# Sixteen-head attention on one core: turned outputs behind the selectors, another bank for the maxima, and spreads in pairs

## The chip, the cores and the metric

The kernel runs on one core of a Trainium2 chip. The metric is the device time of one execution in microseconds. Three runs of the kernel before took 1970.56, 1975.47 and 1978.23 us; the median is 1975.47.

## The reference, cut to what matters

Four layers, each an attention over a context and a feed-forward part, on x of 32 batches x 128 tokens x 128 features. Three places have attention with 16 heads of 8 features:

```
X2:  x = x + attention(layernorm(x), ctx)        # 120 keys, a mask over keys
F2:  h = ln1(y) + self_attention(ln1(y))         # 128 keys, no mask; y = layernorm(x)
X3:  x = x + attention(layernorm(x), ctx)        # 120 keys, a mask over pairs

attention(q, kv):
    Q, K, V = q @ Wq.T + bq, kv @ Wk.T + bk, kv @ Wv.T + bv      # in 16 heads of 8
    scores  = Q @ K.T / sqrt(8)                                   # (X3: not scaled)
    scores  = where(mask, -large, scores)
    return (softmax(scores) @ V) @ Wo.T + bo
```

## The kernel before, in words

`program` (L2460) runs ten parts one after the other. `many_heads` (L1645) is called three times: X2 (L2468, mask "keys"), F2 (L2469, own keys) and X3 (L2471, mask "pairs"). The trace calls the tiles of X2 and X3 both X_..., those of F2 F_....

A slot treats 4 batches (QUAD) in 8 steps (STEPS); 8 slots attend. A step treats one batch and 8 of its 16 heads. While a slot attends to its batches, the same slot projects the next four (`slot.project`; the last slot has nothing to project and issues two `keep_warm` matmuls in a step instead).

Head layout. Features lie on partitions, 8 to a head. Each product of Q and K is computed with fp16 halves (a high and a low part); a "spread" matmul (L2086) with constant 0/1 weights copies the 8 features of a head four times into a block of 32 rows, so that the scores matmul over 32 rows adds all products of halves. The weights `spread` come with `small`. Before, spread g contracts all 128 feature rows and takes the heads g, 4+g, 8+g, 12+g to the four row blocks. A score matmul (L2159) reads one block of 32 rows: row block j, group g. The eight heads of a step t are two row blocks, given by `slot.rows(t, i)`: blocks 0 and 1 for t = 0, 3, 4, 7 and 2 and 3 for t = 1, 2, 5, 6.

The stages of a step t on TensorE, in the order of the program before: the result of a batch (L2099, L2102, odd t), the LEAD item, the turn of the outputs of step t-4 (two transposes, L2113), the turn of a finished batch's outputs (L2118, even t), the turn of the maxima of t-1 (L2124, a matmul with the identity over all 128 rows), in X3 the mask of the turned scores (L2131, two of 512 columns), the mask of the scores (X2: L2147, two one-row matmuls of 480 columns in two row groups; X3: L2153, two of 480 columns over all rows), the scores of t (L2159, eight), the turned scores of t-2 (L2172, eight), the selectors that subtract the maxima (L2178, eight), the values of t-3 (L2197, sixteen with 32 columns of weights) and the TRAIL item. Each waits for the semaphore that its input and its bank need.

Items are the projection of the next slot: X_T (turn of the normed x), QUERIES, KEYS, VALUES, and the eight spreads Q[0..3], K[0..3]. LEAD items go to the bank SIDE, TRAIL items to PROJ. `taken` names the semaphore that says that the item before in that bank was read. ScalarE reads X_T, the high parts of QUERIES and KEYS (L1858) and the spreads (L1862), VectorE makes the low parts (L1941) and V (L1947).

VectorE in step t: low parts of the item of t-1, reciprocals and outputs of t-4 (L1963, L1965), sum into x (L1973, odd t), maxima of t (L1978), their high and low bf16 parts (L1985, L1987), statistics, norms, V. ScalarE in step t: outT (L1872), negT (L1874), LEAD item, exp of t-2 (L1882, L1885), OT of t-3 (L1890), TRAIL item.

Banks: scores in banks 0 and 1, turned scores in 2 and 3, OT_BANK (4) holds the values' results, OUT_TURNED and NEG_TURNED, TAIL (5) holds O_TURNED and RESULT, SIDE is 6 and PROJ is 7. A bank is not read by one engine while another writes it, so whoever writes into one waits for its last reader: the values wait for `negT_made` (t-1), the outputs' turn for `out_made` of the step before.

`later_loads` (L263) is issued by SP at the start of the first experts' part (L654).

Of the kernel before, what the change touches and what calls it, by code (L numbers as in the profile page):

```python
# [18 lines left out]
QUAD = 4  # L19
# [59 lines left out]
class Core:  # L79


    def __init__(self, nc, ctx, ins, outs):
# [25 lines left out]
        self.results = nc.dram_tensor("results", (2 * B * S, D), F32).ap()  # L108
        self.rest_in = ctx.enter_context(nc.semaphore("rest_in"))
# [153 lines left out]
def later_loads(c, eng):  # L263
# [9 lines left out]
    eng.dma_start(c.w3_in[:, 2, :], c.ins["L3_ffn_w_down"]).then_inc(c.w3_sem, 16)  # L273
    eng.dma_start(c.raw_by_key[:, :], c.ins["mask2"].rearrange("o (b k) -> k (o b)", k=KEYS), allow_slow_non_contiguous=True
# [1370 lines left out]
def many_heads(c, n, own, mask):  # L1645
# [11 lines left out]
    with ExitStack() as ctx:  # L1657
# [39 lines left out]
        if own:  # L1697
            LEAD = (None, None, None, Q[0], Q[2], K[0], K[2], K[3])
            TRAIL = (X_T, QUERIES, KEYS_, VALUES, Q[1], Q[3], K[1], None)
        else:  # L1700
            LEAD = (None, None, K[0], K[1], K[2], K[3], Q[2], None)
            TRAIL = (KEYS_, X_T, QUERIES, VALUES, Q[0], Q[1], Q[3], None)
        ORDER = [item for pair in zip(LEAD, TRAIL) for item in pair if item]
# [5 lines left out]
        IN_SIDE, IN_PROJ = [item for item in LEAD if item], [item for item in TRAIL if item]  # L1709
# [29 lines left out]
        OUT_TURNED, NEG_TURNED = OT_BANK[:, 2 * S:3 * S], OT_BANK[:, 3 * S:4 * S]  # L1739
# [97 lines left out]
        def _(act):  # L1837
# [26 lines left out]
            def run(slot):  # L1864
                for t in range(slot.steps):
                    b, turned = slot.batch(t, 6), slot.runs(t - 1)
                    if turned:
                        act.wait_ge(neg_turned.sem, slot.at(neg_turned, t - 1))
                    if b is not None:
                        act.wait_ge(out_turned.sem, slot.at(out_turned, b))  # L1870
                        act.wait_ge(o_done.sem, slot.at(o_done, b - 2))
                        nc.scalar.activation(outT[:, b % 2, :], OUT_TURNED, ACT.Copy).then_inc(outT_made.sem, 1)  # L1872
                    if turned:
                        nc.scalar.activation(negT[:, (t - 1) % 2, :], NEG_TURNED, ACT.Copy).then_inc(negT_made.sem, 1)  # L1874
# [12 lines left out]
                    if slot.runs(u):  # L1887
                        act.wait_ge(pv_done.sem, slot.at(pv_done, u))
                        act.wait_ge(o_turned.sem, slot.at(o_turned, u - 2))
                        nc.scalar.activation(OT[:, u % 2, :], OT_BANK[:, 0:2 * S], ACT.Copy).then_inc(oT_made.sem, 1)  # L1890
                    item_read(slot, slot.trail(t))
# [19 lines left out]
        def _(dve):  # L1911
# [40 lines left out]
            def run(slot):  # L1952
                for t in range(slot.steps):
                    if t >= 1:
                        low_parts(slot, slot.trail(t - 1))
                    u = t - 4
                    if slot.runs(u):
                        b, half = u // 2, slot.rows(u, 0)[0] // 2
                        dve.wait_ge(o_turned.sem, slot.at(o_turned, u))
                        if u % 2 == 0:  # L1960
                            dve.wait_ge(out_turned.sem, slot.at(out_turned, b - 2))
                        by_head = O_TURNED.rearrange("q (h w) -> q h w", h=HALF)
                        nc.vector.reciprocal(rcp[:, u % 2, :], by_head[:, :, DH]).then_inc(inverted.sem, 1)  # L1963
                        dve.wait_ge(inverted.sem, slot.at(inverted, u))
                        nc.vector.tensor_tensor(out[:, b % 2, half * HALF:(half + 1) * HALF, :], by_head[:, :, 0:DH],  # L1965
                                                rcp[:, u % 2, :].unsqueeze(2).broadcast_to([S, HALF, DH]), ALU.mult
                                                ).then_inc(out_made.sem, 1)
                    done = slot.batch(t, 7)
                    if done is not None:
# [81 lines left out]
        def _(pe):  # L2051
            for t in (projected, neg_turned, pv_done, o_turned, out_turned, o_done):
                pe.sem_inc(t.sem, t.credit)
            def item_made(slot, item):

                s, dst = slot.s, place_of(item, slot)
                if slot is not FIRST:
# [3 lines left out]
                    elif s > 1:  # L2061
                        pe.wait_ge(*taken(bank[-1], s - 1))
# [496 lines left out]
```

## Time and profile before

| | |
|---|---|
| median of three runs | 1975.47 us (1970.56 to 1978.23) |
| the profiled execution | 1966.78 us |
| its span, first to last instruction | 1965.0 us |
| TensorE busy | 1564.3 us (80%) |
| VectorE busy | 1476.6 us (75%) |
| ScalarE busy | 1191.9 us (61%) |
| GpSimd busy | 148.8 us (8%) |
| maxima of X2 and X3 (L1978) | 128 of 1157 ns, 45.9 us idle before |
| maxima of F2 (L1978) | 64 of 1217 ns, 1.0 us idle before |

Busy time is the union of an engine's instructions. A matmul's duration has its way through the array in it, so groups of matmuls that follow each other overlap in the list; what a group costs TensorE is the distance from its first start to the next group's. "idle before" is the time that an engine stood still ahead of a group, with what released it.

### The profile page before, as it was taken

Reading aid. Unit: us, or ns where it says so; the run is one execution under the profiler, and the core shown is the slowest. Engines: PE = TensorE matmul, PEld = TensorE weight load, DVE = VectorE, ACT = ScalarE, POOL = GpSimd, SP = SyncE. Lnnn points to the kernel's source line nnn. Section 1 sums busy time; section 2 is a strip of 40 time slices with the busy share of each in tenths; the row PEclk is TensorE's granted clock in tenths of the full one; section 3 lists DMA queues with packets and bytes.
Section 4 is the critical chain, followed back from the end, with each engine's and each line's share of the span. In section 5 each row is a group of like instructions: output and inputs, shape, how many; then the busy total and the mean of one; then the engine's idle time right before and its main releaser. Section 6 shows DMA issues by size and latency. Waiting matters only on the chain. (4 is left out here: it accounts for less than half of the span.)

```text
span 1965.0 us, 47525 instructions
## 1 busy us (share of the span) xinstructions
PE 1564.3 (80%) x17091; PEld 1013.5 (52%) x17098; DVE 1476.6 (75%) x3615; ACT 1191.9 (61%) x2318; POOL 148.8 (8%) x164
## 2 busy tenths in 40 slices
PE   6779999999999755078999899973199569999465
PEld 4546666666665532035666466653088436665233
DVE  6778777787787668877777689966299676666678
ACT  4565555555555538847777587752089556665376
POOL 0000000000000000000000000006656400000000
PEclk9879999999999868589999899985599889999755
DMA  7249600000000200000012000001122310000000
GB/s 281 50 99 200 95 0 0 0 0 0 0 0 0 76 6 1 0 7 17 13 30 71 1 3 3 2 2 44 60 65 78 106 44 12 7 12 2 1 12 32
DMA packets 74972, 70.26 MB, mean 36 GB/s; under 512 B 8672, under 2 KB 65890, under 8 KB 74411
## 3 DMA queue, kind: packets, MB, share of 16 engines
q1 hardware_dynamic: 70063, 57.47, 12.0%
q0 software_dynamic: 4544, 8.47, 1.3%
q8 instruction: 113, 1.85, 0.4%
q10 hardware_dynamic: 192, 1.98, 0.2%
q14 instruction: 60, 0.49, 0.1%
HBM read 40.16 MB, written 28.66 MB: 35 GB/s over the span
## 5 line engine op out<-in xcount | busy, mean ns | idle before, releaser
L917 PE MATMUL banks<-E_XT,arena 128*128 (+1 forms) x1536 | 374.5, 380 | 7.8 <-ACTq L837 7.8
L847 ACT ACTIVATE E_H<-E_h 128x512 f16<-128x512 f32 x256 | 161.3, 630 | 225.0 <-DVE E_h L875 225.0
L875 DVE SCALAR_TENSOR_TENSOR E_h<-banks,E_act_out 128x512 f32<-128x512 f32 x256 | 176.3, 689 | 108.5 <-ACT E_act_out L856 104.4
L937 PEld LDWEIGHTS banks<-arena,E_H 128*128 128x128 f16 x3072 | 186.7, 98 | 76.2 <-DVE E_H L881 30.8
L937 PE MATMUL banks<-arena,E_H 128*128 128x128 f16 x3072 | 213.4, 219 | 8.3 <-DVE E_H L881 8.3
L917 PEld LDWEIGHTS banks<-E_XT,arena 128*128 128x128 f16 x1536 | 140.0, 98 | 130.3 <-ACTq L837 7.9
L1978 DVE TENSOR_REDUCE X_neg_max<-banks 128x8 f32<-128x960 f32 x128 | 148.0, 1157 | 45.9 <-PE banks L2159 45.6
L881 DVE SCALAR_TENSOR_TENSOR E_H<-E_h,E_H 128x512 f16<-128x512 f32 x256 | 174.4, 681 | 0.0
L856 ACT ACTIVATE E_act_out<-banks 128x512 f32<-128x512 f32 x256 | 148.4, 580 | 0.0
L1885 ACT ACTIVATE X_PT<-banks 120x1024 f32<-120x1024 f32 x64 | 65.6, 1025 | 56.1 <-PE banks L2178 56.0
L1631 PE MATMUL banks<-wide,G_WT_down 128*128 128x512 f32 x48 | 23.6, 633 | 80.2 <-DVE wide L1586 80.2
L1071 POOL DMA_INDIRECT results<-wide,E_xt x78 | 80.7, 1035 | 60.7 <-ACT wide L1133 40.6
L2197 PE MATMUL banks<-X_PT,X_V 120*32 120x128 f32 x2048 | 82.5, 279 | 2.3 <-ACT X_negT L1874 1.3
L1882 ACT ACTIVATE X_PT<-banks,X_shut_by_key 120x1024 f32<-120x1024 f32 x64 | 71.4, 1115 | 17.7 <-PE banks L2178 15.6
L1978 DVE TENSOR_REDUCE F_neg_max<-banks 128x8 f32<-128x1024 f32 x64 | 77.9, 1217 | 1.0 <-PE banks L2159 0.9
L2086 PE MATMUL banks<-X_halves,small 128*128 128x480 f16 (+1 forms) x256 | 71.8, 379 | 3.7 <-DVE X_halves L1941 3.6
L899 DVE SCALAR_TENSOR_TENSOR X<-banks,E_tmp,X 128x128 f32 (+1 forms) x256 | 71.7, 342 | 1.1 <-PE banks L937 1.1
L1885 ACT ACTIVATE F_PT<-banks 128x1024 f32<-128x1024 f32 x64 | 65.9, 1030 | 7.8 <-PE banks L2178 7.6
L2113 PE MATMUL banks<-small,X_OT 128*128 128x128 f32 x256 | 53.9, 292 | 17.5 <-ACT X_OT L1890 16.8
L2217 PE MATMUL banks<-ident 128*128 128x512 bf16 x108 | 35.6, 432 | 36.4 <-PEq L144 36.4
L1117 ACT ACTIVATE E_g<-banks,small 128x256 f32<-128x256 f32 x156 | 61.8, 500 | 0.0
L1329 PE MATMUL banks<-E_H,arena 128*128 128x256 f16 x468 | 58.8, 274 | 2.5 <-DVE E_H L1249 0.9
(412 smaller groups left out, 3566.0 us busy)
## 6 DMA issues: line engine op xcount, KB each, us to landing
by_expert<-wide SPq DMA_DIRECT2D x1, 16770.0 KB, 95.5
E_xt<-by_expert SPq DMA_DIRECT2D x39, 130.0 KB, 2.2
wide<-results SPq DMA_DIRECT2D x8, 512.0 KB, 4.8
L_ctxT<-in_ctxT SPq DMA_DIRECT2D x16, 240.0 KB, 3.1
X_ctxT<-in_ctxT SPq DMA_DIRECT2D x16, 240.0 KB, 2.6
X<-in_x SPq DMA_DIRECT2D x4, 512.0 KB, 4.8
arena<-in_L_ffn_w_gate SPq DMA_DIRECT2D x8, 256.0 KB, 3.6
arena<-in_L_ffn_w_up SPq DMA_DIRECT2D x8, 256.0 KB, 4.0
```

The source lines that it names most:

```text
L847: nc.scalar.activation(H[:, u % 2, 0, :], h[:, u % 2, :], ACT.Copy, scale=H_UP).then_inc(h_high.sem, 1)
L856: nc.scalar.activation(act_out[:, t % 2, :], c.bank[t % 2][:, :], ACT.Silu, scale=1 / (X_UP * W_UP)).then_inc(acted.sem, 1)
L875: nc.vector.scalar_tensor_tensor(out=h[:, t % 2, :], in0=c.bank[2 + t % 2][:, :], scalar=1 / (X_UP * W_UP), in1=act_out[:, t % 2, :], op0= ...
L881: nc.vector.scalar_tensor_tensor(out=H[:, u % 2, 1, :], in0=h[:, u % 2, :], scalar=H_UP, in1=H[:, u % 2, 0, :], op0=ALU.mult, op1=ALU.subtract
L899: last = nc.vector.scalar_tensor_tensor(out=Xb, in0=c.bank[6 + e % 2][:, b * D:(b + 1) * D], scalar=factor[:, bass.ds(first + b, 1), e % E ...
L917: last = nc.tensor.matmul(bank[:, :], W[:, e, w_part, at:at + 128], XT[:, x_part, bass.ds(turn.i * TOK, TOK)], start=(k == 0), stop=(k == 2))
L937: last = nc.tensor.matmul(c.bank[6 + e % 2][:, b * D:(b + 1) * D], H[:, u % 2, h_part, b * S:(b + 1) * S], W[:, e % E, w_part, D_COLS + f ...
L1071: nc.gpsimd.indirect_dma_start(c.results, bass.IndirectOffsetOnAxis(xt[:, t % XBUF, k, D:D + 1].bitcast(I32), 0), y[:, t % 2, k, :], None, ...
L1885: nc.scalar.activation(PT[:, u % 2, :], ST_BANKS[0:NK, :], ACT.Exp).then_inc(exped.sem, 1)
L1978: nc.vector.tensor_reduce(neg_max[:, :], by_head.rearrange("q i (g k) -> q i g k", g=GROUPS), AX.X, ALU.max, negate=True).then_inc(maxed.s ...
L2086: last = nc.tensor.matmul(dst[:, 0:width], spread[:, 2 * k + half, g, :], halves[:, k, half, 0:width], start=(half == 0), stop=(half == 1))
L2197: last = nc.tensor.matmul(OT_BANK[32 * g:32 * g + 32, i * S:(i + 1) * S], V[:, slot.place(u), b, GROUPS * slot.rows(u, i)[0] + g, :], PT[: ...
```

## The change

1. Spreads. The weights are laid out anew by sixteen DMAs on SP's queue at the end of `later_loads`: spread g now takes the neighbouring heads 4g to 4g+3 to the four row blocks, and reads only the 32 feature rows that hold them. Two items are made at a time, their halves in turn, in different row groups and banks. V and the outputs are indexed in the new order.
2. The items' plan. MADE names what TensorE makes at the end of each step: QUERIES, KEYS, (Q0, Q1), (Q2, Q3), VALUES, (K0, K1), (K2, K3), nothing. X_T is made at the start of step 0. LEAD and TRAIL now say only when ScalarE reads an item.
3. The order of TensorE in a step: X_T (t = 0), scores of t, maxima's turn of t-1, mask of the turned scores, turned scores and selectors of t-2, result, outputs' turn of t-4, the batch's outputs' turn, values of t-3, items.
4. NEG_TURNED moves from OT_BANK to TAIL. The maxima's turn now waits also for `negT_made` (t-2), `out_made` (t-5) and `added`; result and outputs' turn for `negT_made` (t-1); the values no longer for `negT_made`, but for `outT_made`.
5. VectorE does maxima and parts ahead of outputs and sum. ScalarE makes outT behind OT.
6. Before the first slot all four K spreads are made together, the Q spreads in pairs.

The diff, cut to its core:

```diff
+    at, width = SMALL["spread"]
+    part = lambda ap: ap.rearrange("d (w g j x) -> d w g j x", w=4, g=GROUPS, j=GROUPS)
+    for g in range(GROUPS):
+        rows = slice(32 * g, 32 * g + 32)
+        for w in range(4):
+            eng.dma_start(part(c.w("spread"))[rows, w, g, :, :], part(c.ins["small"][:, at:at + width])[rows, w, :, g, :]
+                          ).then_inc(c.spread_in, 16)
...
+        MADE = ((QUERIES,), (KEYS_,), (Q[0], Q[1]), (Q[2], Q[3]), (VALUES,), (K[0], K[1]), (K[2], K[3]), ())
+        LEAD = (X_T, None, None, Q[1], Q[3], None, K[1], K[3])
+        TRAIL = (QUERIES, KEYS_, Q[0], Q[2], VALUES, K[0], K[2], None)
+        IN_SIDE, IN_PROJ = [X_T, KEYS_, Q[0], Q[2], K[0], K[2]], [QUERIES, Q[1], Q[3], VALUES, K[1], K[3]]
...
-        OUT_TURNED, NEG_TURNED = OT_BANK[:, 2 * S:3 * S], OT_BANK[:, 3 * S:4 * S]
+        OUT_TURNED, NEG_TURNED = OT_BANK[:, 2 * S:3 * S], TAIL[:, 3 * S:4 * S]
...
+            def spread_made(slot, items):
...
+                for half in range(2):
+                    for item in items:
+                        g = item[1]
+                        rows = slice(32 * g, 32 * g + 32)
+                        last = nc.tensor.matmul(place_of(item, slot)[:, 0:width], spread[rows, 2 * k + half, g, :],
+                                                halves[rows, k, half, 0:width], start=(half == 0), stop=(half == 1))
+                        if half == 1:
+                            last.then_inc(projected.sem, 1)
...
                         last.then_inc(scored.sem, 1)
+                    if slot.runs(t - 1):
+                        pe.wait_ge(low_part.sem, slot.at(low_part, t - 1))
+                        if slot.runs(t - 2):
+                            pe.wait_ge(negT_made.sem, slot.at(negT_made, t - 2))
+                        if slot.runs(t - 5):
+                            pe.wait_ge(out_made.sem, slot.at(out_made, t - 5))
+                        if slot.batch(t - 1, 7) is not None:
+                            pe.wait_ge(added.sem, slot.at(added, slot.batch(t - 1, 7)))
+                        nc.tensor.matmul(NEG_TURNED, neg_parts[:, :, :].rearrange("q f w -> q (f w)"), c.ident16[:, :],
+                                         start=True, stop=True, skip_group_check=True).then_inc(neg_turned.sem, 1)
...
                         last.then_inc(shifted_down.sem, 1)
...
+                    u = t - 4
+                    if slot.runs(u):
+                        pe.wait_ge(oT_made.sem, slot.at(oT_made, u))
+                        if slot.runs(t - 1):
+                            pe.wait_ge(negT_made.sem, slot.at(negT_made, t - 1))
...
-                        if slot.runs(t - 1):
-                            pe.wait_ge(negT_made.sem, slot.at(negT_made, t - 1))
-                        elif slot.batch(t, 6) is not None:
-                            pe.wait_ge(outT_made.sem, slot.at(outT_made, slot.batch(t, 6)))
+                        if slot.batch(t - 1, 6) is not None:
+                            pe.wait_ge(outT_made.sem, slot.at(outT_made, slot.batch(t - 1, 6)))
```

## Rows read from the trace of the kernel before

**Rows 1.** Windows of X2, F2 and X3: busy time of each engine, granted clock.

```profile
core 0: us, PE busy (x) PEld busy (x) DVE busy (x) ACT busy (x) POOL busy (x), PEclk, DMA share, GB/s
...
889.00:1091.00 202.00, 190.67 (x3216) 123.93 (x3212) 152.13 (x423) 151.40 (x300) 0.00 (x0) 0.98 0.10 31
...
1111.00:1307.00 196.00, 180.72 (x3103) 116.33 (x3101) 169.09 (x489) 148.37 (x306) 0.00 (x0) 0.97 0.01 2
1588.00:1830.00 242.00, 229.78 (x3338) 141.51 (x3338) 160.64 (x434) 149.50 (x305) 0.00 (x0) 1.00 0.03 9
```

**Rows 2.** The maxima of X2, F2, X3: ns min/median/max, first and last start us.

```profile
L1978 DVE TENSOR_REDUCE X_neg_max<-banks x64: 1147/1158/1159, 889.4 to 1085.1; 128x8 f32<-128x960 f32 x64
...
L1978 DVE TENSOR_REDUCE F_neg_max<-banks x64: 1212/1216/1226, 1115.2 to 1301.2; 128x8 f32<-128x1024 f32 x64
...
L1978 DVE TENSOR_REDUCE X_neg_max<-banks x64: 1157/1158/1160, 1594.7 to 1824.3; 128x8 f32<-128x960 f32 x64
```

**Rows 3.** Waits of weight loads in X2: us in total, times, longest.

```profile
PEld banks L2113 <- ACT X_OT L1890: 21.1, 36, 1.2
```

**Rows 4.** TensorE in X3, in order of time: start us, us, what.

```profile
1702.77 0.44 PE L2113 MATMUL banks<-small,X_OT 128*128 128x128 f32 x2
1703.05 0.27 PE L2118 MATMUL banks<-small,X_out 128*128 128x128 f32 x1
...
1703.21 0.59 PE L2131 MATMUL banks<-ident,wide 128*120 128x512 bf16 x2
1703.64 0.57 PE L2153 MATMUL banks<-wide,ident 128*128 128x480 bf16 x2
1704.14 0.23 PE L2159 MATMUL banks<-X_KS,X_QS 32*128 32x120 f16 x2
...
1704.44 0.39 PE L2178 MATMUL banks<-X_negT,selector 32*120 32x128 bf16 x8
1704.75 0.65 PE L2197 MATMUL banks<-X_PT,X_V 120*32 120x128 f32 x16
1705.33 0.60 PE L2086 MATMUL banks<-X_halves,small 128*128 128x512 f16 x2
1705.77 0.38 PE L2099 MATMUL banks<-small,X_outT 128*128 128x128 f32 x2
```

**Rows 5.** TensorE in X2, in order of time.

```profile
961.22 0.23 PE L2124 MATMUL banks<-ident,X_neg_parts 128*128 128x128 bf16 x1
961.39 0.37 PE L2147 MATMUL banks<-wide,ones 1*128 1x480 bf16 x2
961.60 0.21 PE L2159 MATMUL banks<-X_KS,X_QS 32*128 32x120 f16 x2
961.61 0.27 PE L2172 MATMUL banks<-X_QS,X_KS 32*120 32x128 f16 x2
```

**Rows 6.** TensorE in the first step of X2.

```profile
888.72 0.37 PE L2159 MATMUL banks<-X_KS,X_QS 32*128 32x120 f16 x8
889.02 1.07 PE L2075 MATMUL banks<-X_ctxT,small 128*128 128x480 f32 x2
```

**Rows 7.** TensorE in X3: QUERIES and what follows them.

```profile
1689.98 1.13 PE L2075 MATMUL banks<-X_xnT,small 128*128 128x512 f32 x2
1690.94 0.38 PE L2099 MATMUL banks<-small,X_outT 128*128 128x128 f32 x2
```

**Rows 8.** VectorE in X2, in order of time, with idle time and its releaser.

```profile
967.53 0.72 DVE L1941 SCALAR_TENSOR_TENSOR X_halves<-banks,small,X_halves 128x480 f16<-128x480 f32 x1 [0.89 <-ACT X_halves L1858]
968.16 0.20 DVE L1963 RECIPROCAL X_rcp<-banks 128x8 f32<-128x8 f32 x1
...
968.73 1.15 DVE L1978 TENSOR_REDUCE X_neg_max<-banks 128x8 f32<-128x960 f32 x1
969.99 0.18 DVE L1985 CAST X_neg_parts<-X_neg_max 128x32 bf16<-128x32 f32 x1
...
970.31 0.29 DVE L1991 BATCH_NORM_STATS2 stats<-X 128x6 f32<-128x128 f32 x1
```

**Rows 9.** The last DMA issue of `later_loads` on SP's queue.

```profile
82.15 0.49 SPq L274 DMA_DIRECT2D raw_by_key<-in_mask  x1
```

More of the change, by code:

```diff
@@ L1708, in many_heads @@
         NTH_WHOLE = {item: k for k, item in enumerate(WHOLE_ORDER)}
-        IN_SIDE, IN_PROJ = [item for item in LEAD if item], [item for item in TRAIL if item]
         ITEMS = len(ORDER)
@@ L1955, in run @@
                         low_parts(slot, slot.trail(t - 1))
[L1956 to L1969, printed above, removed]
-                        X, stats6 = c.X[:, slot.turn * QUAD + done, :], c.stats6[:, slot.turn * QUAD + done, :]
-                        dve.wait_ge(o_done.sem, slot.at(o_done, done))
-                        h = c.inner[:, slot.turn * QUAD + done, :] if own else X
-                        nc.vector.tensor_tensor(h, normed_once[:, slot.place(done), done % QUAD, :] if own else X, RESULT, ALU.add
-                                                ).then_inc(added.sem, 1)
                     if slot.runs(t):
@@ L2075, in item_made @@
                     last = nc.tensor.matmul(dst[:, 0:width], c.w(n + w), src[:, :], start=True, stop=True)
-                elif item == VALUES:
+                else:
                     for b in range(QUAD):
@@ L2079, in item_made @@
                                                 c.w(n + "_wv"), start=True, stop=True)
-                else:
-                    k, g, width = (0, item[1], TOK) if item in Q else (1, item[1], QUAD * NK)
-                    pe.wait_ge(low_made.sem, low_made.at(s, nth_whole(KEYS_ if k else QUERIES, slot)))
-                    if slot is FIRST and item == Q[1]:
-                        pe.wait_ge(v_made.sem, v_made.at(0, 0))
-                    for half in range(2):
-                        last = nc.tensor.matmul(dst[:, 0:width], spread[:, 2 * k + half, g, :], halves[:, k, half, 0:width],
-                                                start=(half == 0), stop=(half == 1))
                 last.then_inc(projected.sem, 1)
@@ L2126, in run @@
-                    u = t - 2
-                    if mask == "pairs" and slot.runs(u):
-                        pe.wait_ge(exped.sem, slot.at(exped, u - 1))
-                        at = (slot.turn * QUAD + u // 2) * NK
-                        for i in range(2):
-                            nc.tensor.matmul(ST_BANKS[0:NK, i * 512:(i + 1) * 512].rearrange("k (g q) -> k g q", g=GROUPS),
-                                             shut[:, at:at + NK], c.ident16[:, :].unsqueeze(1).broadcast_to([S, GROUPS, S]),
-                                             start=True, stop=False, skip_group_check=True)
+                    if slot.project and t == 0:
+                        item_made(slot, X_T)
@@ L2208, in _ @@
             keep_warm(c, PROJ, 8)
-            for item in FIRST_ORDER:
+            for item in (X_T, KEYS_, QUERIES, VALUES):
                 item_made(FIRST, item)
+            spread_made(FIRST, K)
+            for pair in (Q[0:2], Q[2:4]):
+                spread_made(FIRST, pair)
             slots(run)
```

143 lines of the change are left out of this document (87 added, 56 removed).

## Prediction

> **What bounds the kernel now.** The change touches only the three sixteen-head layers X2, F2 and X3. I read them in this order: the windows of the three layers, the maxima (one for each of 64 steps), the waits of the weight loads, and then one step of each engine in time. The windows [rows 1] show TensorE busy for 191 of 202 us, 181 of 196 and 230 of 242, at a granted clock of 0.97 or more of the 2.4 GHz level; VectorE has more to do in F2 (169 us) than in X2 or X3. The first and the last maximum [rows 2] give the step: 195.7/63 = 3.11 us in X2, 186.0/63 = 2.95 in F2, 229.6/63 = 3.64 in X3. A slot of 8 steps is thus 24.9, 23.6 and 29.1 us.
>
> The waits [rows 3] say what TensorE lacks: the turn of the outputs (L2113) stands ahead of the scores and waits for ScalarE's copy OT; X2 loses 21 us there. But a step of X3 in order of time [rows 4] is nearly without holes: what sets the end there is the sum of TensorE's work. So I cost every edit by the distance from one group's start to the next group's start, which leaves the pipelined tail out.
>
> Before, from such distances: outputs' turn 0.28 (1702.77 to 1703.05), mask of the turned scores 0.43, mask of the scores 0.50, scores and turned scores together 0.30 (1704.14 to 1704.44), selectors 0.31, values 0.58, one spread 0.44 (1705.33 to 1705.77) [rows 4]. A slot has eight spreads. Two prices hide in these. First, the masks' two matmuls have 512 and 480 columns, 0.43 and 0.40 us at 2.4 GHz; the second, which is followed by a 32-row matmul, takes 0.50. Going **from a full matmul to a 32-row one costs 0.10 us**; the same 0.10 stands between the maxima's turn and the mask row in X2 (0.17 from 961.22 to 961.39, against the 0.06 that is left where a full matmul follows, by its 128 columns) [rows 4, 5]. Second, sixteen matmuls of 120 or 128 columns, 16 x 0.052 = 0.83 us if alone, take 0.30: scores of step t stand in one half of the row groups, turned scores of t-2 in the other, and the latter start (961.61) right beside the first scores (961.60), before the remaining scores that the program has ahead of them [rows 5]. **Four row groups run at once.** In the first step of a layer the eight scores are alone and take 0.30 until a full matmul starts (888.72 to 889.02) [rows 6]: two at once, and a switch.
>
> **The change, part by part.**
>
> (a) Spreads in pairs. A spread now reads the 32 rows of its own group, and two of them in different row groups and banks (SIDE and PROJ) alternate. The nearest row is the mask row of X2: two 480-column matmuls in two row groups, 961.39 to 961.60, 0.21 us for both [rows 5]. So a pair costs two halves of 0.22, 0.44 us, instead of 0.88. Bounds: 0.44 and, not side by side, 0.88. I take 0.44: 4 pairs x 7 slots x 0.44 = 12.3 us less in each layer.
>
> (b) The maxima's turn (a full 128-row matmul) now stands between scores and turned scores. They can't share the four row groups any more: 0.30 (alone, with the switch) + 0.22 (eight turned scores, two at once, 4 x 0.055) instead of 0.30 together is +0.22 us, 64 times: +14.1 us in each layer. That alone eats (a). In X3 the mask of the turned scores (full) now stands right before 32-row ones: 0.10 more in each step, +6.4.
>
> (c) The outputs' turn now stands right before the values (a matmul with 32 columns of weights). No row shows a full matmul ahead of those. Bounds 0 and 0.10 by the switch of [rows 4]; I take 0.06, since the turn's last 0.06 (0.28 for two transposes, of which the bare pair is 0.22) is part of it: +3.8 in each layer.
>
> (d) Four times in a slot a full item (or, in X3, a pair before the full mask) now stands next to the other kind, at 0.10: 4 x 7 x 0.10 = +2.8 in each layer.
>
> (e) Three of the four pairs are in row groups that the next step's scores don't use (Q2 and Q3 before step 4, K0 and K1 before 6, K2 and K3 before 7). As the turned scores do in [rows 5], mask row and scores can run beside the pair: 3 x 7 x 0.41 = -8.6 in X2, scores alone 3 x 7 x 0.20 = -4.2 in F2, nothing in X3, whose mask is full. Bounds: nothing, or all; I take all.
>
> TensorE's work: X2 -12.3+14.1+3.8+2.8-8.6 = -0.2; F2 +4.2; X3 -12.3+14.1+6.4+3.8+2.8 = +14.8.
>
> (f) The waits that go. OT(t-4) is made in the step before and is now asked for 1.2 us later, so the wait of [rows 3] ends. What is late next? The maxima's turn now waits for out_made(t-5) and added, which VectorE makes behind its maxima. From the start of a reduction VectorE needs 1.26 (968.73 to 969.99), 0.32 for the two parts, and 0.57 for outputs and sum (968.16 to 968.73), so 2.15 us with its last instruction's end at 2.3, and 2.05 where there is no sum [rows 8]. Queued behind that wait are turned scores, selectors, outputs and values; ScalarE's exp waits for them. Usually the reduction begins 0.65 us after the step and the wait has 2.7 or more until the next scores are done: no stall. In steps 1 and 2, where VectorE has first the low parts (0.72 us, after a wait of 0.89 for ScalarE [rows 8]), the reduction begins at 1.6; I work out, step by step with these distances, stalls of 0.2 (scores of step 3 for maxed) and 0.4 (its maxima's turn), and 0.3 after step 6: 0.9 us a slot in X2. How much is stalled now: the distances of a step of X2 are 0.17 (maxima's turn), 0.21, 0.30, 0.31, 0.58 and 0.28, 1.85 in all, 14.8 a slot; eight spreads are 3.5, QUERIES 0.96 [rows 7], and by that KEYS and VALUES as much and X_T half, 3.4 together; the result and its turn, 0.4 in each second step, are an estimate from the outputs' turn, 1.6. That is 23.3 of 24.9: 1.6 stalled, after 0.9. X3 has 0.63 for its full masks and 0.06 instead of 0.17 more in each step, 28.2 of 29.1, about 1.0 stalled, after about none, since its longer step covers the 1.6 in steps 1 and 2. X2: 8 x -0.65 = -5. X3: 8 x -1.0 = -8.
>
> (g) F2 is VectorE's. It is busy for 169 us [rows 1], 21.1 a slot, and a step has pauses between instructions that hang on each other, 0.10 behind the reduction (968.73 + 1.15 to 969.99) and some 0.05 more [rows 8], 1.2 a slot: 22.3. Now X_T and QUERIES are both made in step 0: QUERIES alone hold TensorE 0.96 us (1689.98 to 1690.94 [rows 7]), TensorE's step 0 is 3.5 us against 2.0 of VectorE, and VectorE then waits 1.4 us for the high part of QUERIES, and 0.3 for VALUES. 22.3+1.7 = 24.0 against 23.6 us now: 8 x 0.4 = +3. TensorE's +4.2 lies beside that.
>
> (h) ScalarE: outT moves behind OT, 0.3 us of an engine with free time; nothing. Q1, Q3, K1 and K3 are read a step later, but each before its bank is asked for. SP: sixteen DMA issues of 0.49 us at 82 us [rows 9], 8 us more on a queue that then has nothing until the block's end near 120; the first reader is at 880. Nothing; without that cover, 8 us. The first turns: the pairs of Q come 0.2 us earlier in each layer, -0.5 in all. VectorE's outputs in another order of the same 64 elements: nothing.
>
> Sum: X2 -0.2-5 = -5; F2 +3; X3 +14.8-8 = +7; start -0.5: **+4 us**. The profiled execution took 1966.8 us with its span of 1965.0, the median of three is 1975.5, 0.4% more; the difference is the same on either, so I forecast 1975.5+4, **1979 us**.
>
> The Trainium skill, "TensorEngine Tiling (Array Packing)", Key Properties, says that changing the tiling mode drains TensorE; that speaks against this change, which adds four changes of mode to a step, and the trace agrees at 0.10 us each [rows 4]. By that rule (c) would be 0.10 and the sum +9. The Trainium skill, "TensorE: Matmul & The Clock Gate", Part 3, says that matmuls start in strict program order; the trace differs, since turned scores start before scores that stand ahead of them [rows 5]. By that rule a pair would cover only its last half, 0.2 us in X2, and the sum would be +8.
>
> **Rivals.**
> - Faster: a matmul of all rows behind small ones doesn't drain, and the values follow for nothing. For it: the 0.30 of [rows 6] was measured once a layer, at a start. Then (b) loses 0.10 a step in X2 and X3 (-12.8) and (c) falls (-7.6): 1979-20 = 1959 us. Chance 0.26.
> - Slower: the maxima's turn waits for VectorE's outputs in more steps than 3 and 7. It decides where outputs and sum come later than the scores of the next step, that is where the reduction begins over 1 us after the step's start. VectorE then pushes its lateness through the slot: 0.5 us more in two steps of each of 24 slots, 24 us in all, or no cover by the pairs (+8.6 in X2) with half of that (+12): 1979+22 = 2001 us. For it: VectorE's waits before the low parts, 0.89 us at 967.53 [rows 8], stay. Against: TensorE's step is longer than VectorE's in X2 and X3. Chance 0.25.
> - The change doesn't do what it says: the pairs run one after the other. Then TensorE gets 12.3 us more in X2 and X3 and loses the cover in X2: 1979+33 = 2012 us. Against: [rows 5]. Chance 0.07.
>
> **How the numbers follow.** My case, gain and loss cancel, has 0.42 and its own range of 1965 to 1985. A measurement of this kernel tells about 0.5%, 10 us, from no change. Faster 0.26, within 0.5% 0.42, slower 0.32. Each side has more in it than 1 in 10, so the range takes both rivals in: 1956 to 2003 us; the last rival lies outside.
>
> **What the profile after would show.** Pairs: the group of spreads with 32 rows, two starts within some ns, 0.44 us a pair. (b): scores' first start to the maxima's turn 0.30, turned scores to selectors 0.22, no interleaving of the two. (c): distance from the outputs' turn to the values. (f): no wait of L2113 for OT; waits of the maxima's turn for out_made at two or three places a slot. Slots of 24.2, 24.0 and 30.1 us by the starts of the maxima. Wrong would be: an X3 that is shorter than before, an X2 that is longer, or an F2 below 23.6.

## The result, and the profile after

The changed kernel is slower: 2025.72 us (median of four runs, 2021.13 to 2035.9), against 1974.63 (1970.56 to 1978.23) for the kernel before. The ratio is 1.0269, with a 95% interval of 1.024 to 1.0298: about 51 us more, where 4 were forecast, and outside the range. The profiled execution took 2035.9 us with a span of 2034.1; the four runs follow the granted clock (2021.13 at 0.872, 2022.47 at 0.871, 2028.96 at 0.866, 2035.9 at 0.861), so the profile shows the longest of them. The span is 69.1 us longer than before. Two experiments below had one run each in a slower state (2056.97 us in experiment 3, 2072.92 in experiment 8); nothing here rests on those two.

The windows of the changed kernel's three layers, with each layer's start apart (they answer to [rows 1]):

```profile
core 0: us, PE busy (x) PEld busy (x) DVE busy (x) ACT busy (x) POOL busy (x), PEclk, DMA share, GB/s
884.00:888.00 4.00, 1.05 (x8) 0.17 (x8) 2.67 (x6) 1.92 (x5) 0.00 (x0) 0.80 0.24 61
888.00:963.00 75.00, 71.76 (x766) 43.87 (x767) 41.33 (x107) 41.34 (x78) 0.00 (x0) 0.58 0.03 8
963.00:1110.00 147.00, 143.51 (x2360) 92.68 (x2360) 112.59 (x309) 108.59 (x218) 0.00 (x0) 1.00 0.13 38
...
1136.00:1194.00 58.00, 51.37 (x568) 29.24 (x566) 36.76 (x95) 35.74 (x67) 0.00 (x0) 0.65 0.01 1
1194.00:1352.00 158.00, 150.09 (x2441) 93.41 (x2435) 132.86 (x382) 114.96 (x235) 0.00 (x0) 0.98 0.01 2
...
1645.00:1893.00 248.00, 244.03 (x3240) 134.31 (x3232) 154.96 (x415) 152.08 (x295) 0.00 (x0) 0.99 0.03 8
```

The first 75 us of X2 in the kernel before:

```profile
888.00:963.00 75.00, 70.05 (x1123) 44.53 (x1123) 56.82 (x153) 56.49 (x110) 0.00 (x0) 0.95 0.04 12
```

Two things are to be seen. X2 starts at a granted clock of 0.58, where before had 0.95: in the same 75 us TensorE issues 766 matmuls instead of 1123. From 963 us on the clock is full, and the layer takes longer all the same, as X3 does at 0.99.

The maxima of the three layers (answering to [rows 2]):

```profile
L1966 DVE TENSOR_REDUCE X_neg_max<-banks x64: 1147/1158/1159, 891.2 to 1109.2; 128x8 f32<-128x960 f32 x64
...
L1966 DVE TENSOR_REDUCE F_neg_max<-banks x64: 1210/1218/1226, 1140.9 to 1351.7; 128x8 f32<-128x1024 f32 x64
...
L1966 DVE TENSOR_REDUCE X_neg_max<-banks x64: 1148/1158/1159, 1649.7 to 1892.7; 128x8 f32<-128x960 f32 x64
```

First to last: 218.0, 210.8 and 243.0 us, against 195.7, 186.0 and 229.6. That is 22.3 + 24.8 + 13.4 = 60.5 of the 69.1; the other 8.6 lie before, between and behind the layers. To tell the steps' own length from the clock, take one slot at full clock, from the maximum of a step to that of the same step in the next slot. Maxima of the changed kernel in X2, F2 and X3:

```profile
1008.50 1.16 DVE L1966 TENSOR_REDUCE X_neg_max<-banks 128x8 f32<-128x960 f32 x1 [0.17 <-PE banks L2146]
...
1033.97 1.16 DVE L1966 TENSOR_REDUCE X_neg_max<-banks 128x8 f32<-128x960 f32 x1 [0.17 <-PE banks L2146]
...
1240.70 1.22 DVE L1966 TENSOR_REDUCE F_neg_max<-banks 128x8 f32<-128x1024 f32 x1
...
1266.08 1.21 DVE L1966 TENSOR_REDUCE F_neg_max<-banks 128x8 f32<-128x1024 f32 x1
...
1740.48 1.16 DVE L1966 TENSOR_REDUCE X_neg_max<-banks 128x8 f32<-128x960 f32 x1 [0.89 <-PE banks L2146]
...
1772.19 1.16 DVE L1966 TENSOR_REDUCE X_neg_max<-banks 128x8 f32<-128x960 f32 x1 [0.90 <-PE banks L2146]
```

25.47, 25.38 and 31.71 us. The same two maxima of X3 in the kernel before:

```profile
1693.46 1.16 DVE L1978 TENSOR_REDUCE X_neg_max<-banks 128x8 f32<-128x960 f32 x1 [0.28 <-PE banks L2159]
...
1723.04 1.16 DVE L1978 TENSOR_REDUCE X_neg_max<-banks 128x8 f32<-128x960 f32 x1 [0.28 <-PE banks L2159]
```

29.58 us. In this way every kernel here gets three slots at full clock; a layer has 7 with items and one without. "Layer" is the time from the first to the last maximum in the profiled execution, and the last two columns are the ratio of the times to the kernel before:

| us | slot X2 | slot F2 | slot X3 | layer X2 | layer F2 | layer X3 | median against before | 95% |
|---|---|---|---|---|---|---|---|---|
| before | 24.96 | 23.61 | 29.58 | 195.7 | 186.0 | 229.6 | | |
| the change | 25.47 | 25.38 | 31.71 | 218.0 | 210.8 | 243.0 | 1.0269 | 1.024 to 1.0298 |
| e1_order_back | 24.33 | 23.70 | 28.89 | 200.2 | 188.8 | 225.5 | 1.0029 | 1.0013 to 1.0045 |
| e2_full_rows | 27.90 | 26.65 | 32.96 | 220.9 | 205.5 | 250.7 | 1.034 | 1.0323 to 1.0358 |
| e3_first_scores | 25.47 | 25.39 | 31.71 | 207.4 | 211.9 | 245.7 | 1.0376 | 1.0309 to 1.0443 |
| e4_maxima_last | 24.06 | 24.17 | 30.11 | 196.7 | 195.5 | 238.7 | 1.0095 | 1.0065 to 1.0124 |
| e5_warm | 25.47 | 25.39 | 31.71 | 204.3 | 200.8 | 246.9 | 1.0275 | 1.0242 to 1.0307 |
| e6_order_back_warm | 24.33 | 23.7 | 28.89 | 197.1 | 186.8 | 226.3 | 1.0008 | 0.999 to 1.0026 |
| e8_before_warm | 24.96 | 23.61 | 29.59 | 201.4 | 185.9 | 229.7 | 0.9994 | 0.9978 to 1.0011 |
| e9_maxima_ahead | 25.70 | 25.57 | 29.96 | 209.6 | 210.8 | 235.2 | 1.0223 | 1.0164 to 1.0283 |
| e10_order_back_first | 24.33 | 23.7 | 28.89 | 195.9 | 188.2 | 228.0 | 0.9991 | 0.9974 to 1.0009 |

At full clock the change thus costs 7 x 0.51 = 3.6 us in X2, 7 x 1.77 = 12.4 in F2 and 13.4 in X3, 29 us in all. Beyond it X2 has 22.3 - 3.6 = 18.7 us and F2 24.8 - 12.4 = 12.4 us. Of these, 18.2 lie in X2's first two slots (33.25 and 36.54 us) and 11.4 in F2's first three; the other 1.5 are in the last slots. In those first slots the records show 64.9 us at the 1.2 GHz level in X2 from 886.4 on, and 47.7 us in three stretches in F2; before had 6.8 and 10.2.

What TensorE does in one slot at full clock, X2, F2 and X3, before:

```profile
1014.90:1039.86 24.96, 23.94 (x416) 15.81 (x412) 19.56 (x55) 19.52 (x39) 0.00 (x0) 1.00 0.52 157
1235.58:1259.19 23.61, 22.36 (x392) 14.66 (x392) 21.38 (x65) 18.63 (x39) 0.00 (x0) 1.00 0.01 3
1741.05:1770.63 29.58, 28.70 (x432) 18.13 (x429) 20.08 (x56) 18.93 (x39) 0.00 (x0) 1.00 0.04 10
```

and with the change:

```profile
1037.44:1062.91 25.47, 24.77 (x409) 16.20 (x408) 19.95 (x55) 19.51 (x39) 0.00 (x0) 1.00 0.30 99
1281.60:1306.99 25.39, 23.90 (x393) 14.99 (x392) 21.93 (x63) 19.14 (x39) 0.00 (x0) 1.00 0.01 3
1803.89:1835.61 31.72, 31.72 (x426) 17.67 (x426) 20.20 (x56) 20.07 (x39) 0.00 (x0) 1.00 0.03 9
```

TensorE is busy 0.83, 1.54 and 3.02 us longer in a slot. Its idle time goes from 1.02 to 0.70 us in X2, from 1.25 to 1.49 in F2 and from 0.88 to nothing in X3.

One step of X3 on TensorE (answering to [rows 4]): start, duration, group.

```profile
1751.03 0.60 PE L2088 MATMUL banks<-X_halves,small 32*128 32x512 f16 x4
1751.57 0.58 PE L2140 MATMUL banks<-wide,ident 128*128 128x480 bf16 x2
1752.08 0.38 PE L2146 MATMUL banks<-X_KS,X_QS 32*128 32x120 f16 x8
1752.39 0.23 PE L2158 MATMUL banks<-ident,X_neg_parts 128*128 128x128 bf16 x1
1752.46 0.59 PE L2165 MATMUL banks<-ident,wide 128*120 128x512 bf16 x2
1752.98 0.43 PE L2177 MATMUL banks<-X_QS,X_KS 32*120 32x128 f16 x8
1753.26 0.39 PE L2183 MATMUL banks<-X_negT,selector 32*120 32x128 bf16 x8
1753.57 0.49 PE L2195 MATMUL banks<-small,X_outT 128*128 128x128 f32 x2
1753.99 0.23 PE L2198 MATMUL banks<-X_bo_parts,ones 3*128 3x128 bf16 x1
1754.15 0.44 PE L2209 MATMUL banks<-small,X_OT 128*128 128x128 f32 x2
1754.52 0.65 PE L2229 MATMUL banks<-X_PT,X_V 120*32 120x128 f32 x16
1755.09 0.60 PE L2088 MATMUL banks<-X_halves,small 32*128 32x512 f16 x4
```

No group waits for another engine: the step is the sum of TensorE's distances. From scores to maxima's turn 0.31, maxima's turn to mask 0.07, mask to turned scores 0.52, these to selectors 0.28: the parts of (b), without any interleaving of scores and turned scores. Scores and turned scores thus take 0.59 us instead of 0.30 together. The outputs' turn to the values takes 0.37, the pair 0.54.

### The profile page after: what moved, and what is told of

Same layout as the page of the kernel before. It is cut to its first block and busy times, and to the rows that moved or that the text cites. A ratio compares the mean times of both kernels' runs of the same rounds, so it can differ in the third digit from the quotient of the medians.

```text
span 2034.1 us, 48106 instructions
## 1 busy us (share of the span) xinstructions
PE 1648.3 (81%) x17098; PEld 1037.3 (51%) x17098; DVE 1484.8 (73%) x3615; ACT 1205.4 (59%) x2318; POOL 149.3 (7%) x164
## 5 line engine op out<-in xcount | busy, mean ns | idle before, releaser
L2229 PE MATMUL banks<-X_PT,X_V 120*32 120x128 f32 x2048 | 86.8, 290 | 0.0
L1874 ACT ACTIVATE X_negT<-banks 128x128 bf16<-128x128 f32 x128 | 35.8, 279 | 62.5 <-PE banks L2158 62.4
L1890 ACT ACTIVATE X_OT<-banks 128x256 f32<-128x256 f32 x128 | 49.3, 385 | 33.2 <-PE banks L2229 33.1
L2229 PEld LDWEIGHTS banks<-X_PT,X_V 120*32 120x32 f32 x2048 | 50.3, 113 | 23.2 <-issue 21.7
```

Source lines behind the costliest of these rows:

```text
L2229: last = nc.tensor.matmul(OT_BANK[32 * g:32 * g + 32, i * S:(i + 1) * S], V[:, slot.place(u), b, GROUPS * g + slot.rows(u, i)[0], :], PT[: ...
```

## The experiments

Four theories. **A**: the order in a step costs TensorE's time at full clock; the maxima's turn between scores and turned scores is most of it. **B**: the pairs don't give what (a) says. **C**: the clock falls because of the way the first slot starts. **D**: the new waits for VectorE set F2's pace. The theories in the recorded expectations are lettered run by run. Where an edit is an order of stages, it is shown in words.

**1. Pairs and the items' plan alone, everything else in the order of before.** e1_order_back.

```diff
-  X_T, scores, maxima's turn, mask, turned scores, selectors, result, outputs' turn, values, items
+  result, X_T, outputs' turn, batch's turn, maxima's turn, masks, scores, turned scores, selectors, values, items
-  NEG_TURNED = TAIL[:, 3 * S:4 * S]       # VectorE: maxima ahead of outputs; ScalarE: OT ahead of outT
+  NEG_TURNED = OT_BANK[:, 3 * S:4 * S]    # VectorE: outputs ahead of maxima; ScalarE: outT ahead of negT
```

> The changed kernel with the order of before on all engines (outputs' turn and maxima's turn ahead of the scores, maxima in the values' bank, VectorE's outputs ahead of its maxima, outT with negT), but with the spreads in pairs and the new plan of items. Theory A (the order costs TensorE: more changes between full and small matmuls, and scores and turned scores no longer side by side): the slots at full clock fall from 25.5, 25.4 and 31.7 us in X2, F2 and X3 to about 23.8, 24.0 and 28.2, and the time from 2026 us to 1960 to 1985, less than before or equal, since the pairs save TensorE 1.4 us or more a slot. Theory B (the new plan of items, with X_T and QUERIES both in step 0, or the pairs make it slower): slots stay at 25 and 31 us and the time above 2010 us.

1976.73 us against 1970.77, 1.0029 (1.0013 to 1.0045). By the table the slots fall by 1.14, 1.68 and 2.82 us against the change: the order, with the bank and the two engines' orders that go with it, costs that, and against the kernel before the pairs leave 0.63 and 0.69 us a slot in X2 and X3 and nothing in F2. (F2's later slots are 24.05.) The F2 slot also tests (g): this run has X_T and QUERIES in step 0 as the change has, VectorE waits there for the high part of QUERIES seven times, 6.9 us in all, and the slot is 0.09 us longer than before. So the plan of the items alone costs F2 next to nothing. In the layers the gain is lost again at the starts: X2 is 4.5 us longer than before, though its slots are shorter.

**2. The change with spreads over 128 rows, one after the other.** e2_full_rows. The weights are laid out beforehand, so the sixteen DMAs and the wait for them are gone too.

```diff
-  place_of(item, slot)[:, 0:width], spread[rows, 2 * k + half, g, :], halves[rows, k, half, 0:width]
+  place_of(item, slot)[:, 0:width], spread[:, 2 * k + half, g, :], halves[:, k, half, 0:width]
-  spread[(p // 32 * GROUPS + g) * DH + p % DH, which, g, p] = stands
+  spread[(g * GROUPS + p // 32) * DH + p % DH, which, g, p] = stands
```

> The changed kernel with spreads that contract all 128 rows (zeros in the other rows, weights laid out beforehand, no DMAs for them), in the same order and pairs, so that two of a pair can't run side by side. If pairs run side by side and cover scores, as theory A has it: a pair takes 0.88 instead of 0.44 to 0.52 us, the slot of X3 rises from 31.7 to about 33.2 and that of X2 from 25.5 to about 27.5, the time by 25 to 40 us to 2050 to 2066. If the pairs gain nothing (theory B), 2026 within 8 us. If the sixteen DMAs cost something, it would be faster.

2038.02 us, 1.034 (1.0323 to 1.0358). The slots are 2.43, 1.27 and 1.25 us longer than with pairs. That refutes B. The slots are near those expected, the time is not (2050 to 2066 us): this kernel loses less in its first slots. Three pairs of X2 run beside mask row and scores, as (e) had it; TensorE in X2 of the changed kernel shows it:

```profile
1049.84 0.39 PE L2088 MATMUL banks<-X_halves,small 32*128 32x512 f16 x2
1049.86 0.37 PE L2134 MATMUL banks<-wide,ones 1*128 1x480 bf16 x2
1050.07 0.38 PE L2088 MATMUL banks<-X_halves,small 32*128 32x512 f16 x1
...
1050.13 0.32 PE L2146 MATMUL banks<-X_KS,X_QS 32*128 32x120 f16 x6
```

This run also separates clock from order. Its mean clock is 0.885, that of before (0.886), and yet it takes 67 us more than before. Its slots account for 7 x 2.94 + 7 x 3.04 + 21.1 = 63 of them. All four of its runs have a clock of 0.884 to 0.889; the change's four have 0.861 to 0.872, and 22 of its 51 us lie outside the slots at full clock.

**3. Slot 1's X_T behind the first scores.** e3_first_scores. In the changed kernel TensorE stands for X_T's input ahead of X2's first scores:

```profile
886.36 1.05 PE L2088 MATMUL banks<-X_halves,small 32*128 32x512 f16 x8 [3.02 <-DVE X_V L1952]
889.13 1.15 PE L2100 MATMUL banks<-small,X_xn 128*128 128x128 f32 x4 [1.72 <-DVE X_xn L1931]
```

```diff
-                    if slot.project and t == 0:
+                    if slot.project and t == 0 and slot.s > 1:
                         item_made(slot, X_T)
...
                         last.then_inc(scored.sem, 1)
+                    if slot.s == 1 and t == 0:
+                        item_made(slot, X_T)
```

> The changed kernel with X_T of the first slot of each layer behind the first scores. In the changed kernel TensorE is idle 1.7 us and more there for VectorE's norms, and the granted clock is 0.5 from about 884 to 962 us. Theory C (the hole at the start costs clock): X2 and F2 begin with a shorter stretch at half clock, 10 to 25 us less in all. Theory D (the stretch at half clock has another reason, waits in the first slots): the first two slots of X2 stay at 33 and 37 us and the time within 5 us of 2026.

1.0376 (1.0309 to 1.0443), with runs of 2022.35, 2028.43 and 2047.65 us, 2.6 to 3.9% above the 1970.77 of before. The first maximum comes 3.3 us sooner (887.9), but the clock falls at 883.0 already, before the scores. In this profile, the fastest run, X2 has 34.1 us at half clock instead of 64.9 and its layer is 10.6 us shorter; F2 has 47.7 as before the edit, and no run is faster than the change's fastest. Moving X_T alone is not enough.

**4. The maxima's turn behind the selectors, in its old bank.** e4_maxima_last.

```diff
-  scores, maxima's turn, mask of turned scores, turned scores, selectors, result, outputs' turn, values
+  mask of turned scores, mask of scores, scores, turned scores, selectors, maxima's turn, result, outputs' turn, values
   # ScalarE copies the maxima behind the LEAD item; the values wait for negT_made (t-1) again
-  NEG_TURNED = TAIL[:, 3 * S:4 * S]
+  NEG_TURNED = OT_BANK[:, 3 * S:4 * S]
```

> The changed kernel with the maxima's turn behind the selectors, in the values' bank, and the mask of the turned scores ahead of the scores' mask, so that scores and turned scores run side by side again and a step has one pair of changes less; ScalarE copies the maxima after the lead item. Theory A: 0.3 to 0.4 us less in each step, slots of about 22.8, 24.0 and 28.7 us, the time 1945 to 1980 us. Theory E (the wait of the values for the copied maxima, now only 0.6 us behind their turn, takes its place): slots fall by less than 1 us and the time stays above 2005.

1990.41 us, 1.0095 (1.0065 to 1.0124). The slots are 1.41, 1.2 and 1.60 us shorter than the change's, half of what A expected and more than the rival had. Both are at work: in a slot of X3 TensorE is busy 2.55 us less (29.17 instead of 31.72), but idle 0.94 instead of 0. TensorE in X3 of this kernel:

```profile
1752.09 0.23 PE L2185 MATMUL banks<-ident,X_neg_parts 128*128 128x128 bf16 x1
1752.15 0.39 PE L2205 MATMUL banks<-small,X_OT 128*128 128x128 f32 x2
1752.78 0.30 PE L2212 MATMUL banks<-small,X_out 128*128 128x128 f32 x1 [0.23 <-ACT X_negT L1875]
```

This wait for ScalarE's copy recurs: in all it is 7.4 us in X3 (29 times), 12.3 in X2 and 11.0 in F2. So the order costs TensorE what A says, and taking it back this way pays a part of it again.

**5. The change with fillers at the start.** e5_warm.

```diff
             spread_made(FIRST, K)
+            keep_warm(c, c.bank[6], 13)
...
+            pe.wait_ge(qk_made.sem, qk_made.at(0, 2 * GROUPS - 1))
+            keep_warm(c, c.bank[2], 5)
```

> The changed kernel with matmuls that only fill time before the first slot of each sixteen-head layer: 13 of 512 columns between the K and the Q spreads, where TensorE stood idle for 3.0 us, and 5 once all Q and K are copied, before X_T. The order in the slots is as in the changed kernel. Theory C (the idle stretch at the start of a layer is what the clock falls after): X2 begins at full clock, its first two slots fall from 33 and 37 to about 26, the time falls by 10 to 20 us to 2006 to 2016. Theory D (the clock falls for the waits in the slots): half clock stays for 24 to 65 us in X2, the time within 6 us of 2026. The slots at full clock stay 25.5, 25.4 and 31.7 with either.

1.0275 (1.0242 to 1.0307): no change in time. The first 75 us of X2 in this kernel:

```profile
888.00:963.00 75.00, 68.71 (x934) 42.16 (x936) 50.93 (x131) 50.18 (x96) 0.00 (x0) 0.86 0.04 12
```

In the profiled execution the clock of X2's start is 0.86 instead of 0.58, and the layer is 13.7 us shorter; the median is not. The changed kernel's profile was its slowest run, this kernel's nearly its fastest (2021.29 of 2020.4 to 2031.01), so the two profiles overstate the difference. Still, the clock of all four runs here (0.872 to 0.877) is at or above that of the change's four (0.861 to 0.872). The fillers have a price as well: the first maximum of X2 comes at 894.9 instead of 891.2, and the way from X2's last to F2's first takes 34.1 instead of 31.7 us, 6 us together. These fillers win nothing; whether clock and price cancel is not shown.

**6 and 7. The same fillers in e1, and a control.** e6_order_back_warm has them in the kernel of experiment 1; e8_before_warm puts five in the kernel before, ahead of its first Q spread.

```diff
+                if item == Q[0]:
+                    keep_warm(c, c.bank[6], 5)
```

> Pairs and new plan of items with the order of before (slots 24.3, 23.7 and 28.9 us at full clock in the run of that order), with the same filling matmuls before the first slot. Theory C: X2 starts without its 34 us at half clock, 7 us less than without the filling; by slots 5 us less than before in X2 and 5 in X3, so 1960 to 1967 us, 0.2 to 0.6% faster than the kernel before. Theory D: as without the filling, 1977.

> The kernel before with five filling matmuls between its K and Q spreads of the first slot, where TensorE was idle for 1.1 us. A control: how much of a gain comes from filling alone. Theory C: the 7 and 10 us at half clock in X2 and F2 shorten, 0 to 5 us less. Theory D: nothing, within 3 us of before.

1.0008 (0.999 to 1.0026) and 0.9994 (0.9978 to 1.0011). The stretches at half clock in X2 are 13.7 us and two of 3.4 instead of 23.9, 10.2 and 3.4. Against the 1.0029 of experiment 1 this is a hint, 4 us, that the start matters; the intervals overlap, and 1960 to 1967 us were expected where 1971.6 came. The control, five fillers in the kernel before, changes nothing.

**8. Only the maxima's turn and, in X3, the mask of the turned scores moved, ahead of the scores.** e9_maxima_ahead.

```diff
-  scores, maxima's turn, mask of turned scores, turned scores, selectors
+  maxima's turn, mask of turned scores, mask of scores, scores, turned scores, selectors
```

> The changed kernel with one edit: the maxima's turn (and in X3 the mask of the turned scores) ahead of the scores, still in the bank of the turned outputs and with the same waits. Scores and turned scores are side by side again. Theory A: X3, which has no waits, gets 0.3 us a step or 2.0 to 2.5 us a slot less, from 31.7 to about 29.5. In X2 and F2 the maxima's turn now stands ahead of the scores with its wait for VectorE's outputs, so that part of the gain is given back: slots between 23.5 and 26. Theory B: X3 stays above 31.

X3's slot goes from 31.71 to 29.96, 1.75 us, less than the 2.0 to 2.5 expected. That is a balance of two: TensorE is busy 2.80 us less (28.92 instead of 31.72), or 0.35 a step, but idle 1.04 us in a slot that had no idle time, because its maxima's turn now waits for VectorE (7.0 us in X3 for the outputs, 18 times, and 2.0 for the parts). Scores and turned scores run together again. TensorE in X3 of this kernel:

```profile
1750.37 0.23 PE L2164 MATMUL banks<-X_KS,X_QS 32*128 32x120 f16 x2
1750.39 0.27 PE L2177 MATMUL banks<-X_QS,X_KS 32*120 32x128 f16 x2
...
1750.66 0.39 PE L2183 MATMUL banks<-X_negT,selector 32*120 32x128 bf16 x8
1750.98 0.49 PE L2195 MATMUL banks<-small,X_outT 128*128 128x128 f32 x2
```

Both take 0.29 us in all (1750.37 to 1750.66). In X2 and F2 the slots don't fall (25.70, 25.57): in F2 TensorE is busy 1.24 us less (22.66 instead of 23.90) and idle 1.4 us more, and the weights of the maxima's turn wait for VectorE. Waits in F2 of this kernel (us in total, times, longest):

```profile
PEld banks L2129 <- DVE F_neg_parts L1975: 43.6, 44, 2.1
```

The whole is 1.0223 (1.0164 to 1.0283); the interval overlaps that of the change.

**9. The best of it together.** e10_order_back_first: experiment 1 with the first fillers and slot 1's X_T behind its first scores.

```diff
-                    if slot.project and t == 0:
+                    if slot.project and t == 0 and slot.s > 1:
...
             spread_made(FIRST, K)
+            keep_warm(c, c.bank[6], 13)
```

> Pairs with the order of before, thirteen filling matmuls between K and Q spreads of the first slot, none before X_T, and X_T of the first slot behind its first scores. By theory A the pairs save 0.6 to 0.7 us a slot in X2 and X3 (24.3 and 28.9 against 25.0 and 29.6), 9 to 10 us in all, which the start of a layer gave back in the two runs before (the first slot of X2 took 29.2 to 30.3 us against 25.5). If that was the wait for X_T's norms and the half clock behind it, the first slot of X2 falls to 26 or 27 and the time is 1962 to 1968 us, 0.2 to 0.5% faster than before. If the start keeps its half clock, the time is again that of before, 1971 to 1977.

1970.68 us in 12 runs against 1973.14, 0.9991 (0.9974 to 1.0009). The interval lies below that of experiment 1 (1.0013 to 1.0045), whose order in the slots it shares: what was changed at the start of a layer is worth about 7 us there. The first slot of X2 is still 29.31 us, not the 26 or 27 expected, and 1962 to 1968 us were not reached. No version here is measurably faster than the kernel before.

## Why the prediction was wrong

The step that failed is the sum of TensorE's work. Per slot with items it comes to -0.35 us in X2 (-1.76 + 1.76 + 0.48 + 0.40 - 1.23, for (a) to (e)), +0.28 in F2 and +1.68 in X3. TensorE's busy time rose by 0.83, 1.54 and 3.02 us: the sum is 1.2 to 1.3 us a slot too small in every layer, some 26 us in 21 slots. The waits came out nearer. In X3 TensorE's 0.88 us of idle time in a slot went, where (f) had 1.0; in X2 it fell by 0.32, where (f) had 0.65. By its own sign of being wrong, an X2 that is longer than before, the prediction fails too. Step by step:

- **The pairs, (a) and (e)**: the mechanism was right. (a) was put at 12.3/7 = 1.76 us a slot, in X2 with (e) at 1.76 + 1.2 = 3.0; experiment 2 gives 1.25 in X3 and 2.43 in X2. With (d)'s four switches of 0.10 taken off, that is 1.36 and 2.6: a miss of 0.1 to 0.2 a slot. In F2 the same sum gives 2.0, and experiment 2 1.27. A pair ahead of the full mask takes 0.54 (1755.09 to 1755.63), the 0.44 and a switch.
- **The maxima's turn, (b)**: the mechanism was right, the size too small. In X3 (b) has 0.22 and, for the mask, 0.10 a step, 0.32 together. Scores and turned scores take 0.29 more (the turned scores alone 0.28, where 0.22 was taken), the mask 0.52 instead of 0.43: 0.38 a step, and 0.5 us a slot above the forecast. Experiment 8, which undoes both, frees 0.35 a step; that its slot falls by 0.22 a step, (b)'s first number, is a coincidence, as new waits take the rest.
- **Terms that were too small or absent, (c)**: the outputs' turn to the values is 0.37 (1754.15 to 1754.52), 0.09 more than its 0.28 before [rows 4]: nearly the upper bound, where the sum took 0.06. That is 0.3 us a slot. The result now stands behind 32-row selectors, and its two matmuls take 0.42 (1753.57 to 1753.99) instead of 0.32 before: a switch that no term counted, 0.4 us a slot. With (b) these are 1.2 of the 1.3 us that X3's sum lacks. X3's slot comes out at 31.71 where 30.1 was forecast; half a microsecond of that was in the 29.1 it was counted from, a mean with the short last slot in it, while a slot with items took 29.58.
- **Waits that go, (f)**: the waits for OT ahead of the scores (8.5 us of TensorE's time in X2, 7.5 in X3) went, as forecast, and so came the stall in step 3, 0.27 us where 0.4 was worked out. TensorE in X2:

```profile
1046.95 0.37 PE L2146 MATMUL banks<-X_KS,X_QS 32*128 32x120 f16 x8
1047.59 0.22 PE L2158 MATMUL banks<-ident,X_neg_parts 128*128 128x128 bf16 x1 [0.27 <-DVE X_out L1986]
```

  The slot is 25.47, not 24.2: the saved waits and the cover were used up by the terms above.
- **F2, (g)**: 25.38 a slot, not 24.0, and the cause is another than (g) had. VectorE waits for QUERIES' high part 1.42 us in step 0, as forecast, but experiment 1 has such waits too and a slot of 23.70. What the order adds is TensorE's work: TensorE is busy 23.90 us of a slot of 25.39, VectorE 21.93, and before it was 22.36 and 21.38 of 23.61. So F2 was not VectorE's to begin with, and TensorE's part, forecast at "+4.2" that "lies beside that", does not lie beside it. VectorE, then TensorE in F2:

```profile
1259.75 0.75 DVE L1946 SCALAR_TENSOR_TENSOR F_halves<-banks,small,F_halves 128x512 f16<-128x512 f32 x1 [1.42 <-ACT F_halves L1864]
```

```profile
1266.31 0.22 PE L2158 MATMUL banks<-ident,F_neg_parts 128*128 128x128 bf16 x1 [0.58 <-DVE F_out L1986]
```

  The two engines also wait for each other, TensorE 1.49 us of a slot. How much of F2's 1.77 us would go if only one of these waits went is not shown; in experiment 8 TensorE has less work in F2, waits more, and the slot stays. The slower rival, VectorE's outputs late for the maxima's turn in most slots, was put at 8 us for each layer. TensorE waited for them 1.4 us in X2 (5 times), 6.7 in F2 (13 times) and not at all in X3, so it is not what made the change slower in X2 and X3.
- **The start, (h)**: "the pairs of Q come 0.2 us earlier, -0.5 in all" was wrong. The four K spreads now take one burst of 0.58 us, and the first Q pair, which holds Q[1], waits for V; TensorE stands still 3.02 us, and another 1.72 us for X_T's norms (the rows shown with experiment 3). The kernel before, at the same place:

```profile
885.58 2.14 PE L2086 MATMUL banks<-X_halves,small 128*128 128x512 f16 x8 [1.13 <-DVE X_halves L1941]
```

  The first maximum comes 1.8 us later (891.2 against 889.4).
- **The clock had no term at all.** X2's stretch at the 1.2 GHz level grew from 6.8 to 64.9 us in the profiled execution, F2's from 10.2 to 47.7. In that execution this goes with some 30 us (18.2 + 11.4). That X2's first slots are long where the clock is low shows in the other profiles too: the first two slots are 0.7 us above two at full clock with 6.8 us at the lower level (before), 5.1 with 20.4 (experiment 5), 7.8 to 8.2 with 34.1 (experiments 1, 3 and 4) and 18.8 with 64.9 (the change). It is no fixed rate: experiment 8 has 2.2 with 23.9.

Together: of the 69 us of the profiled execution 29 are the slots at full clock, 30 the first slots of X2 and F2, 1.5 their last, and 9 lie outside the layers. Of the median's 51 us the 29 stand, as the slots at full clock are the same in every profile of that order (experiments 3 and 5); the other 22 come with a lower clock than before in all four runs (see experiment 2) and are not split further.

**What stays open.** What makes the clock fall at the start is not settled. In the changed kernel it falls right behind the hole of 3.02 us in front of the Q pairs, in experiments 1 and 3 within it; experiment 2, with 1.81 us there, has 23.9 us at the lower level, from 892.7 on. But with the hole filled in experiment 5 the median did not move, and experiment 3's runs scatter over 25 us. Filling it and moving X_T together won about 7 us in the order of before (experiment 9); which of the two did it was not tried there. Experiment 1's kernel has slots that are shorter than before by 4.4 us in X2 and 4.1 in X3, and is 6 us slower in the median, 8 in the profile. Of the 16 us that this makes, the profile has 8.9 in X2 (7.4 in its first two slots), 2.2 in F2 and 5 outside the layers; about 7 go with the start, as said, and the rest was not isolated. The part of ScalarE's and VectorE's new orders within the 1.14 to 2.82 us of experiment 1 was not tried alone either.

Of the two rules of the Trainium skill in the prediction, that of "TensorEngine Tiling (Array Packing)", Key Properties (a change of mode drains), has the trace's agreement in more places than were counted: the result at 0.42 behind selectors and the values at 0.37 behind the turn. By it (c) was 0.10, the better number. Against the Trainium skill's "TensorE: Matmul & The Clock Gate", Part 3 (matmuls start in program order), the traces differ again, in a pair whose second halves start at 1050.07, behind the mask row of 1049.86 that the program has after them, and in scores and turned scores that alternate from 1750.37 on.

## What to carry to other kernels

Where matmuls of different row groups run side by side, what stands between them is part of their price: with a full-row matmul of 0.07 us between them, scores and turned scores took 0.59 us instead of 0.30, 0.29 more in each of 64 steps of a layer, 2.3 us a slot, where pairing the spreads won 1.25 to 2.43. Count every change between full and 32-row matmuls, at both ends of each moved group. When an experiment gives back just the number that was forecast, look at busy and idle time apart: experiment 8's 0.22 was 0.35 won and 0.13 lost. Read from both engines' busy time which one sets the pace before you let the other's work "lie beside" it. And look what a faster first slot leaves idle.

## What the runs showed of the hardware

- Eight 32-row matmuls of 480 columns in four row groups took a burst of 0.58 us (882.75), where eight full ones had taken 1.79 (882.65 in the kernel before).
- TensorE in the first 75 us of X2 was busy for 71.76 us at a mean granted clock of 0.58, after holes of 3.02 and 1.72 us in front of it.
- Two kernels with the same slots at full clock (the change and experiment 5) differed by 13.7 us in X2, with 64.9 us at half clock in one and 20.4 in the other; their medians are equal.
